# Reordering the engines' work in a graph layer, and moving some small normalising work between VectorE and ScalarE

## What was changed

In the first stage TensorE turns `h` before it multiplies the new batch by the weights. ScalarE scales the first round's row later, mixes exponentials and hidden chunks in another order, copies `s2_own` earlier, and normalises two of four chunks; VectorE does the other two (`finish_rest`). VectorE puts `add_x`, the edges and the check (`see`) in other places, and runs `vector_late` in step 1. In the last feed-forward ScalarE makes the inverse roots of the last two batches, with a table load ahead of them.

```diff
@@ TensorE @@
             def turn_h(b):
                 pe.wait_ge(summed[1], b)
+                pe.wait_ge(rest_normed, b + 1)
                 pe.wait_ge(norm_ready, b + 1)
...
+                if feed:
+                    turn_h(t - 3)
                 if begin:
                     x_weights(t)
                 if feed:
-                    turn_h(t - 3)
                     for f in range(FC):
@@ ScalarE @@
                 if second:
                     lower(1, t - 2)
-                if first:
-                    lower(0, t - 1)
                 if feed:
                     keep_h(t - 3)
...
-                if feed:
-                    hidden(t - 3, 0)
-                for f in range(C):
-                    if feed and f + 1 < FC:
-                        hidden(t - 3, f + 1)
+                if first:
+                    lower(0, t - 1)
+                for chunks, chunk in (((0,), 0), ((), 1), ((1,), 2), ((2, 3), 3)):
                     if second:
-                        exps(1, t - 2, ((0,), (1, 2), (3,), ())[f])
+                        exps(1, t - 2, chunks)
+                    if feed:
+                        hidden(t - 3, chunk)
                 if first:
                     exps(0, t - 1, range(C))
+                if begin:
+                    act.wait_ge(leaked[0], C * t)
+                    act.wait_ge(xw_ready, t + 1)
+                    act.copy(s2_own[:, :], xw[:, t, :, D + 2]).then_inc(s2_ready, 1)
...
-                if begin:
-                    act.wait_ge(leaked[0], C * t)
-                    act.wait_ge(xw_ready, t + 1)
-                    act.copy(s2_own[:, :], xw[:, t, :, D + 2]).then_inc(s2_ready, 1)
...
                 act.wait_ge(shift0_ready, b + 1)
-                for c in range(C):
+                for c in range(C // 2):
                     last = act.activation(y[0][:, c, :], y[0][:, c, :], ACT.Identity, bias=shift0[:, c:c + 1],
                                           scale=rstd[0][:, c:c + 1])
                 last.then_inc(norm_ready, 1)
@@ VectorE @@
+            def finish_rest(b):
+                for c in range(C // 2, C):
+                    last = dve.tensor_scalar(y[0][:, c, :], y[0][:, c, :], mv[0][:, c, 0:1], rstd[0][:, c:c + 1],
+                                             ALU.subtract, ALU.mult)
+                last.then_inc(rest_normed, 1)
...
                 if first:
                     invert(0, t - 1)
                     scale_rows(t - 1)
+                if isinstance(t, int) and t == 1:
+                    prep.vector_late(dve)
                 if feed:
                     norm_mean(1, t - 3)
-                if begin:
-                    edges(t, par)
+                if second:
+                    add_x(t - 2)
                 if feed:
                     norm_shift(t - 3)
                 if second:
-                    add_x(t - 2)
                     norm_stats(0, t - 2)
                     norm_mean(0, t - 2)
-                if begin:
-                    see(t)
+                if begin and t != 1:
+                    edges(t, par)
                 if second:
                     first_shift(t - 2)
                 if first:
                     keep_hw(t - 1)
+                if begin and t == 1:
+                    edges(t, par)
+                if second:
+                    finish_rest(t - 2)
+                if begin:
+                    see(t)
...
             prep.vector(dve)
-            prep.vector_late(dve)
             steps(dve, step)
@@ the last feed-forward @@
+            nc.scalar.preload_act_table_set("natural_log_exp_and_others")
+            ff.scalar_root(act, 0)
+            ff.scalar_root(act, 1)
...
+    def scalar_root(self, act, n):
+
+        b = self.z.B - 2 + n
+        act.wait_ge(self.mv_ready, self.z.C * (b + 1))
+        act.activation(self.var[:, :], self.mv[:, :, 1], ACT.Ln, bias=self.w["eps"][:, :]).then_inc(self.log_done, 1)
+        act.wait_ge(self.log_done, n + 1)
+        act.wait_ge(self.normed, b)
+        act.activation(self.rstd[:, :], self.var[:, :], ACT.Exp, scale=-0.5).then_inc(self.scalar_rooted, 1)
...
-        self.inverse_root(dve, self.root_step, b, self.mv, self.rstd)
+        if isinstance(b, int) and b >= self.z.B - 2:
+            dve.wait_ge(self.scalar_rooted, b - self.z.B + 3)
+        else:
+            self.inverse_root(dve, self.root_step, b, self.mv, self.rstd)
```

More of the change, by code:

```diff
@@ L399, in graph_layer @@
         shift0, shift0_ready = sb("shift0", [P, C]), sem("shift0_ready")
+        rest_normed = sem("rest_normed")
         xw_done, xw_ready, s1_ready, s2_ready = sem("xw_done"), sem("xw_ready"), sem("s1_ready"), sem("s2_ready")
@@ L809, in rstds @@
                     act.wait_ge(norm_ready, b)
+                    act.wait_ge(rest_normed, b)
                 else:
@@ L875, in norm_mean @@
                     dve.wait_ge(shift0_ready, b)
+                    dve.wait_ge(rest_normed, b)
                 dve.wait_ge(ln_done[k], b)
@@ L973, in tail @@
                 keep_hw(B - 1)
+                finish_rest(B - 2)
                 first_qk.remainder(dve, row[0][:, :], 1, 0)
@@ L986, in tail @@
                 first_shift(B - 1)
+                finish_rest(B - 1)
                 norm_shift(B - 2)
@@ L1817, in __init__ @@
         self.root_step, self.last_root = sem("root_step"), sem("last_root")
+        self.log_done, self.scalar_rooted = sem("log_done"), sem("scalar_rooted")
         self.centred, self.normed, self.stored = sem("centred"), sem("normed"), sem("stored")
```

## What the kernel has to compute

```python
def _gat(h, adj, W, a, out_features):
    Wh = jnp.matmul(h, W)
    Wh1, Wh2 = jnp.matmul(Wh, a[:out_features]), jnp.matmul(Wh, a[out_features:])
    e = jax.nn.leaky_relu(Wh1 + jnp.swapaxes(Wh2, 1, 2), negative_slope=0.2)
    att = jax.nn.softmax(jnp.where(adj > 0, e, NEG), axis=1)
    return jnp.matmul(att, Wh)

# layer 0
h = _gat(_gat(x, adj, W1, a1, F), adj, W2, a2, F)
h = _layernorm(x + h, g_ln1, b_ln1)
x = _layernorm(h + relu(h @ w_ff1 + b_ff1) @ w_ff2 + b_ff2, g_ln2, b_ln2)
# layer 1: q, k, v; softmax of scores; out += (attn * (adj == r)) @ v_r for four r; then
x = _ln(src + attn_out, g1, beta1)
return _ln(x + gelu(x @ W1 + b1, approximate=False) @ W2 + b2, g2, beta2)
```

## Baseline

| | |
|---|---|
| time, median of 3 runs | 1161.25 us (1160.22 to 1161.57) |
| the profiled execution's own time | 1159.68 us |
| its span | 1157.9 us |
| PE busy | 1037.3 us (90%) |
| DVE busy | 927.8 us (80%) |
| ACT busy | 712.7 us (62%) |
| POOL busy | 579.8 us (50%) |

### One profiled run, no edit

How to read it: one execution, slowest core, us unless ns; L and a number is a source line. 1 busy time by engine, 2 the same in 40 slices (tenths; PEclk the granted TensorE clock), 3 DMA queues, 4 the chain that set the end, 5 groups by cost and what they waited for, 6 DMA issues and landing times. The chain is left out here.

```text
span 1157.9 us, 20509 instructions
## 1 busy us (share of the span) xinstructions
PE 1037.3 (90%) x5765; PEld 486.5 (42%) x5765; DVE 927.8 (80%) x2310; ACT 712.7 (62%) x1350; POOL 579.8 (50%) x506
## 2 busy tenths in 40 slices
PE   2688888888887799999999999999999999999995
PEld 2556557556555323333333333333333333244442
DVE  5688788888886678887888888888888888748777
ACT  2476776776775466656665766566656665644442
POOL 3212112112111188887888888888888887700000
PEclk9899999999999799999999999999999999999998
DMA  6231221311114224322331333133313320000000
GB/s 208 75 110 55 68 97 55 105 60 55 56 53 122 53 70 114 96 68 81 105 100 54 96 105 100 49 101 105 100 44 106 105 77 2 1 10 28 36 36 37
DMA packets 49277, 86.84 MB, mean 75 GB/s; under 512 B 8375, under 2 KB 35255, under 8 KB 44218
## 3 DMA queue, kind: packets, MB, share of 16 engines
q1 hardware_dynamic: 47018, 85.59, 24.3%
q10 hardware_dynamic: 2192, 0.47, 0.2%
HBM read 52.19 MB, written 29.36 MB: 70 GB/s over the span
## 5 line engine op out<-in xcount | busy, mean ns | idle before, releaser
L1577 DVE TENSOR_REDUCE top<-b_peak 128x1 f32<-128x512 f32 x488 | 320.4, 685 | 73.7 <-PE b_peak L1256 72.2
L1421 ACT ACTIVATE b_prob<-b_score 128x1024 f32<-128x1024 f32 x256 | 257.9, 1026 | 154.0 <-PE b_score L1271 106.9
L1767 POOL TENSOR_TENSOR b_picked<-b_prob,mask 128x512 f32<-128x512 f32 x192 | 233.8, 1238 | 60.1 <-ACT b_prob L1421 47.8
L1767 POOL TENSOR_TENSOR b_picked<-b_prob,b_mask 128x512 f32<-128x512 f32 x185 | 226.2, 1243 | 56.8 <-ACT b_prob L1421 46.4
L1047 POOL TENSOR_TENSOR a_hw_n<-a_hw,a_inv 128x512 f32<-128x512 f32 x16 | 16.7, 1041 | 217.0 <-issue 163.9
L803 ACT ACTIVATE a_att<-a_att,a_least 128x512 f32<-128x512 f32 x128 | 91.2, 715 | 27.3 <-DVE a_least L832 27.3
L1256 PE MATMUL b_peak<-b_k_stack,b_q_stack 96*128 96x512 bf16 x256 | 98.4, 384 | 6.7 <-DVE top L1577 6.3
L1256 PE MATMUL b_peak<-shared 96*128 96x512 bf16 x232 | 90.3, 390 | 7.6 <-issue 3.7
L452 POOL TENSOR_SCALAR codes<-a_adj_in 128x512 int8<-128x512 int32 x64 | 56.5, 883 | 69.7 <-DVE a_xw_n L892 55.1
L832 DVE CUSTOM_DVE_ANT_0 a_att<-a_att,a_no_edge 128x512 f32<-128x512 f32 x128 | 87.5, 702 | 0.0
L548 PE MATMUL a_mid<-a_h_t,wff 128*128 128x512 f32 x128 | 64.1, 622 | 18.9 <-ACT a_h_t L763 18.9
(11 more groups left out here) (226 smaller groups left out, 1909.5 us busy)
## 6 DMA issues: line engine op xcount, KB each, us to landing
a_adj_in<-in_adj SPq DMA_DIRECT2D x15, 1024.0 KB, 5.1
scratch<-shared SPq DMA_DIRECT2D x32, 384.0 KB, 2.8
shared<-scratch SPq DMA_DIRECT2D x16, 768.0 KB, 6.6
scratch<-shared SPq DMA_DIRECT2D x32, 256.0 KB, 2.1
b_q_stack<-scratch SPq DMA_DIRECT2D x8, 768.0 KB, 5.4
b_k_stack<-scratch SPq DMA_DIRECT2D x8, 768.0 KB, 8.2
a_x_t<-in_x_t SPq DMA_DIRECT2D x16, 256.0 KB, 2.7
xs<-in_x SPq DMA_DIRECT2D x16, 256.0 KB, 5.3
```

The lines of the kernel that those rows point to most:

```text
L1421: act.activation(prob[s % 2][:, 2 * u:2 * u + 2, :], score[u][:, :, :], ACT.Exp, scale=float(DH) ** -0.5).then_inc(sem("exp_ready"), 1)
L1577: dve.tensor_reduce(top[g][:, hh, c:c + 1], peak[hh % 2][:, :], AX.X, ALU.max, negate=True).then_inc(sem("peak_read"), 1)
L1767: pool.tensor_tensor(picked[(NR * s + rel) % 2][:, hh, :], prob[s % 2][:, hh, :], m, ALU.mult).then_inc(sem("picked_pool"), 1)
```

## A guess before measuring

The prediction took VectorE to set the pace in the first stage. Steady steps 8.5, start 4.5 and end 4.2 us sum to 17.2 us off 1161.25 us, giving 1144 us, range 1136 to 1153 us.

## Timing with the edit

Run time went down by 1.6%.

The changed kernel takes 1142.28 us (median of 4, 1141.11 to 1142.98) against 1160.74 us for the kernel before beside it (median of 4, 1159.55 to 1161.57). The ratio is 0.9844, with a 95% interval of 0.9832 to 0.9857: 18.5 us faster, where 17.2 us were forecast.

The account below looks back on a forecast made before the run.

Parts of the forecast that it names:

- The steady steps: First stage: a shorter wait for ScalarE's row gains 0.45 to 0.9 us a step, say 8.5 us over 13 steps.
- the filling of the wait with the mask check: First stage, middle step: VectorE does the mask check inside its 2.43 us wait for ScalarE's scaled row.
- VectorE sets the pace: First stage: VectorE bounds a middle step of about 21.2 us, almost without a gap except one wait of 2.43 us.
- The feared delay: First stage: hidden chunks end 1.8 us later a step, 23.4 us in all, about 1176 us; chance of slower 0.04.
- The start: Start of the kernel: first scores begin up to 7.65 us sooner, as constants move away; net about 4.5 us.
- constants that stick out: Start, one step later: constants moved under a 4.17 us wait for TensorE stick out by some 1.5 to 3.5 us.
- The end: Last feed-forward: ScalarE's roots replace a 2.17 us Newton chain, 2.1 us for each of two batches, 4.2 us.
- The table load: Last feed-forward: ScalarE's table load for the roots falls after its last hidden chunk.

## Afterwards

### Why the prediction was right, and where its sum was off

**The main cause.** The 18.5 us come mostly from the first stage's steady steps, because ScalarE scales the second round's row 0.8 us sooner after the copy of the product. It can do so because two of four normalising activations that stood ahead of that row went to VectorE, which did them while it had to wait for the row anyway. With all four back on ScalarE and the rest of the change in place, copy to first score went from 2.30 to 3.05 us, the step from 20.37 to 21.08 us, and the time to 1152.7 us, 0.9939 of the kernel before instead of 0.9844. Put alone into the kernel before, the same two chunks took the step from 21.19 to 20.45 us and the time to 0.9904 of it.

**The steady steps: right, and a little too small.** The prediction said that the wait of 2.43 us for the row could shrink but not go, and gave 0.45 to 0.9 us a step, 8.5 us over 13 steps. In the traces the lead over the kernel before, read at the copy of the product, grew from 1.24 to 11.30 us in 12 steps, 0.84 us a step, and to 12.88 us at the first exponential of the attention, behind the last steps: 11.6 us in all. The wait fell to 0.49 us, but that is no measure of the gain. Of the 1.94 us that went, VectorE filled 1.1 us (196.72 to 197.83) with its two chunks and the mask check. Only copy to score counts, 3.13 to 2.30 us. When VectorE's old order was put back, the wait grew to 1.09 us and the time stayed at 1142.18 us: with VectorE's mask check ahead of the copy or behind it, copy to score was 2.31 and 2.30 us. So the filling of the wait with the mask check, which the prediction named first, gave next to nothing. It did not shorten the rest of the step either: from first score to copy it takes 18.07 us, as before (18.06), though VectorE's mask check, 0.66 us before, has left that piece. In its place VectorE waits 0.76 us for TensorE's second product; before the change its edges filled that time, and now they come behind. The prediction held that VectorE sets the pace; it does not do so alone.

**The feared delay: it did not come.** The strongest way to a slower kernel was that the feed-forward's hidden chunks, behind exponentials now, would end 1.8 us later and hold up VectorE's sum in the middle of the scores, and TensorE's second round with it. The last chunk ended 7.44 us after the first score against 7.09 us before, and the sum began at 9.11 us against 9.02 us. The delay was 0.35 us and not 1.8 us, and 0.1 us of it was left at the sum.

**The start: the step that failed.** The prediction counted up to 7.65 us free at the start, since in the trace before the first scaled row was made by 12.32 us and the scores began at 19.97 us, less 1.5 to 3.5 us for constants that stick out: 4.5 us net. The lead at the first copy was 1.27 us. The prediction read the row's time from the old order and forgot that the diff moves that row on ScalarE behind the copies of the next batch's product. In step 1 these wait for TensorE until 15.27 us, and TensorE for a load, so the row came at 15.82 us and VectorE waited 5.98 us. With the row ahead of those copies in step 1 alone, the scores began at 12.43 us, the first copy at 27.62 us, and the kernel took 1137.43 us (0.9813 of the kernel before). In that kernel the scores start 7.54 us sooner than before the change and the copy 5.62 us. The Trainium skill says of this in "PSUM — Partial Sum Buffer", section "Engine vs sequencer instructions", that ScalarE's queue is strictly first in, first out; the trace of the changed kernel agrees, with a row that TensorE had made by 11.63 us and that stood until 15.82 us.

The other part of that term, 1.5 to 3.5 us for the constants, came out near its lower end, but only half of it was the constants. In the changed kernel 2.13 us of the lead are lost between the first scores and the copy (3.40 to 1.27 us). The copy starts 1.06 us after TensorE's product ends (30.91 us), where it started 0.03 us after it before: this is what the constants, which kept VectorE busy until then, stick out by. The product itself takes 6.81 us instead of 5.72 us. The granted clock is 1.00 in both, and why the product is longer is not shown. With the row put early in step 1, the copy starts 0.73 us after a product of 6.47 us.

**The end: right.** The prediction took 2.17 us for one Newton chain and 2.1 us for each of two batches, 4.2 us. The last two results moved from 7.28 to 5.28 us apart, the lead over the kernel before grew by 4.0 us (14.60 to 18.6) over the last feed-forward, and with Newton's rounds put back the kernel took 1146.44 us. The table load was hidden: it ran from 1127.84 to 1129.12 us, behind the last hidden chunk, and the variances came at 1128.99 us. The 0.14 us by which the logarithm followed them did not matter, since the root stood 0.5 us before the centring ended.

**What the sum left out.** 1.7 us of the lead arise between the attention's first exponential and the first turn back in the last feed-forward (627.1 us before, 625.4 us after), where the instructions are the same. They go with the two chunks: of the seven kernels traced, the five that have two on VectorE took 625.2 to 625.8 us for this stretch, and the two that have all four on ScalarE 626.7 and 627.1 us, with one execution of each. Half of it is there by the fifth exponential, which comes 9.61 us after the first before and 8.77 us after. TensorE's granted clock was 0.50 in the first 4 us before (1.2 GHz) and 0.59 after, and 0.85 and 1.00 (2.4 GHz) in the next 4 us; in the 12 us ahead TensorE had been busy for 5.86 and 5.46 us. The clock may account for a part, but no run isolates it, and it does not order the kernels: with all four chunks back on ScalarE it was 0.75 and 1.00, and the fifth exponential came after 9.00 us. The cause stays open.

**Luck.** The right total is partly luck: a start that gave 3.2 us too little was made up by steady steps that gave 3.1 us too much, and the 1.7 us in the attention were not foreseen at all.

### What to carry to other kernels

When an engine waits for a short result in every step, measure from the event that starts the chain to its end; the waiting engine's idle time also shrinks when it is given other work, and that alone gains nothing. Look for what stands ahead of the result in the producer's queue, and give part of it to the engine that is waiting. When a diff reorders a pipeline's steps, trace its first step apart: a reordering that costs nothing in steady state can put the first result behind a load.

### What the runs showed of the hardware that was not expected

The first two of the moved constants' six subtractions of 128 columns took 0.28 us each. The next four, while GpSimd coded an adjacency (24.37 to 27.06 us), took 0.63 to 0.67 us. In the kernel with the first row scaled early in step 1 GpSimd began after them, and all six took 0.28 to 0.29 us. The four together cost 1.46 us more than at 0.285 us each, and VectorE worked without a gap from them to the copy, which came 1.06 us after TensorE's product: without this the constants would have stuck out by nothing, by estimate. The Trainium skill, in "GPSIMD Engine Reference", section "1. Specifications", says that GpSimd shares its interfaces to SBUF with VectorE and contends with VectorE instructions that have two SBUF inputs; these have two, and the rows agree.

The contention also showed on GpSimd's side, beside another instruction of VectorE. In a middle step before, the first of GpSimd's four code instructions began 0.02 us after VectorE's edges (219.05 us, for 1.19 us) and took 1.65 us, where the median is 0.61 us; after, the edges come behind the four, and these take 2.69 us together instead of 3.73 us. The mean of the 64 fell from 883 to 623 ns, and with VectorE's old order put back it was 825 ns. It is off the chain of waits here: in the old order the time stayed at 1142.18 us.

The Trainium skill's "ScalarE: Activation LUTs", section "What ACT_TABLE_LOAD costs", gives 1283 ns for the load and about 1380 ns more to drain. The load took 1.28 us here, but no drain shows: it began 0.02 us after the last hidden chunk, and the logarithm 0.01 us after the load.
